# Projecting pass: normalization and turning moved one sequence ahead of the products

## The edit

`xh` and `xl` get two buffers each, and every engine's list is reordered. Before the loop, sequences 0 and 1 are both built, and sequence 0 is normalized, turned and split. In the loop over s the products of s run, with the normalization, turning and splitting of s+1 and the build of s+2 between them. GpSimd's gathers run one sequence further ahead. The instructions themselves are the same.

```diff
-        xh = sb("xh", [P, NT, T], F32R)
-        xl = sb("xl", [P, NT, T], F32R)
+        xh = [sb(f"xh{i}", [P, NT, T], F32R) for i in range(2)]
+        xl = [sb(f"xl{i}", [P, NT, T], F32R) for i in range(2)]
...
                 gather(0)
                 gather(1)
+                norm_pool(pool, nm, power, 0, 0)
+                gather(2)
                 for s in range(B):
-                    norm_pool(pool, nm, power, s, 0)
-                    if s + 2 < B:
-                        gather(s + 2)
+                    if s + 1 < B:
+                        norm_pool(pool, nm, power, s + 1, 0)
+                    if s + 3 < B:
+                        gather(s + 3)
...
 ScalarE:
                 def upper(s, c):
                     act.wait_ge(xt_psum, s * NT + c + 1)
-                    if s > 0:
-                        act.wait_ge(product_psum, s * PRODUCTS)
+                    if s > 1:
+                        act.wait_ge(product_psum, (s - 1) * PRODUCTS)
...
+                for s in range(2):
+                    for z in range(2):
+                        take_tokens(s, z)
+                        exponents(s, z)
+                        take_ext(s, z)
+                for c in range(NT):
+                    upper(0, c)
                 for s in range(B):
+                    ahead, build = s + 1 < B, s + 2 < B
                     upper_product(s, 0)
+                    if build:
+                        take_tokens(s + 2, 0)
+                        exponents(s + 2, 0)
                     upper_product(s, 1)
                     upper_product(s, 2)
+                    if build:
+                        take_ext(s + 2, 0)
+                    if ahead:
+                        upper(s + 1, 0)
+                        upper(s + 1, 1)
                     upper_product(s, 3)
+                    if build:
+                        take_tokens(s + 2, 1)
+                        exponents(s + 2, 1)
+                    if ahead:
+                        upper(s + 1, 2)
+                        upper(s + 1, 3)
                     upper_product(s, 4)
+                    if build:
+                        take_ext(s + 2, 1)
...
 VectorE:
+                def stats(s):
                     dve.wait_ge(h_built, s * 4 + 4)
                     norm_stats(dve, link, nm, built[s % 2])
+
+                def apply(s):
                     if s > 0:
                         dve.wait_ge(xt_psum, s * NT)
                     norm_apply(dve, nm, built[s % 2], x, s, 0).then_inc(x_ready, 1)
+                for s in range(2):
+                    for z in range(2):
+                        tokens(s, z)
+                        selection(s, z)
+                        take_selection(s, z)
+                    if s == 0:
+                        stats(0)
+                        apply(0)
+                for c in range(NT):
+                    lower(0, c)
+                for s in range(B):
+                    ahead, build = s + 1 < B, s + 2 < B
+                    if build:
+                        tokens(s + 2, 0)
+                    if ahead:
+                        stats(s + 1)
                     lower_product(s, 0)
+                    if ahead:
+                        apply(s + 1)
+                    if build:
+                        selection(s + 2, 0)
                     lower_product(s, 1)
+                    if build:
+                        tokens(s + 2, 1)
                     lower_product(s, 2)
+                    if build:
+                        take_selection(s + 2, 0)
+                    if ahead:
+                        lower(s + 1, 0)
+                        lower(s + 1, 1)
                     lower_product(s, 3)
+                    if build:
+                        selection(s + 2, 1)
+                    if ahead:
+                        lower(s + 1, 2)
+                        lower(s + 1, 3)
                     lower_product(s, 4)
                     take_values(s)
+                    if build:
+                        take_selection(s + 2, 1)
...
 TensorE:
+                for s in range(2):
+                    tokens(s, 0)
+                    convolution(s)
+                    selection(s, 0)
+                    tokens(s, 1)
+                    selection(s, 1)
+                for c in range(NT):
+                    turn_x(0, c)
                 for s in range(B):
-                    turn_x(s, 0)
-                    turn_x(s, 1)
-                    if more:
-                        tokens(s + 1, 0)
-                    turn_x(s, 2)
-                    turn_x(s, 3)
+                    ahead, build = s + 1 < B, s + 2 < B
                     product(s, 0)
+                    if build:
+                        tokens(s + 2, 0)
                     product(s, 1)
-                    if more:
-                        convolution(s + 1)
+                    if build:
+                        convolution(s + 2)
                     product(s, 2)
-                    if more:
-                        selection(s + 1, 0)
+                    if build:
+                        selection(s + 2, 0)
+                    if ahead:
+                        turn_x(s + 1, 0)
+                        turn_x(s + 1, 1)
                     product(s, 3)
-                    if more:
-                        tokens(s + 1, 1)
+                    if build:
+                        tokens(s + 2, 1)
+                    if ahead:
+                        turn_x(s + 1, 2)
+                        turn_x(s + 1, 3)
                     product(s, 4)
                     product(s, 5)
-                    if more:
-                        selection(s + 1, 1)
+                    if build:
+                        selection(s + 2, 1)
```

More of the change, by code:

```diff
@@ L626, in upper @@
                     act.wait_ge(xt_psum, s * NT + c + 1)
-                    if s > 0:
-                        act.wait_ge(product_psum, s * PRODUCTS)
-                    act.copy(xh[:, c], ps[X_BANKS[c % 2]][:]).then_inc(hi_ready, 1)
+                    if s > 1:
+                        act.wait_ge(product_psum, (s - 1) * PRODUCTS)
+                    act.copy(xh[s % 2][:, c], ps[X_BANKS[c % 2]][:]).then_inc(hi_ready, 1)
                 def upper_product(s, n):
@@ L637, in upper_product @@
                                    scale=wscale[:, 4:5] if m < NT else wscale[:, 1:2]).then_inc(qhi_ready, 1)
[L639 to L642, removed]
-                for s in range(B):
-                    more = s + 1 < B
-                    upper(s, 0)
-                    upper(s, 1)
-                    if more:
[L648 to L651, removed]
+                for s in range(2):
[5 more added lines that the diff above has]
+                    upper(0, c)
+                for s in range(B):
+                    ahead, build = s + 1 < B, s + 2 < B
                     upper_product(s, 0)
+                    if build:
+                        take_tokens(s + 2, 0)
+                        exponents(s + 2, 0)
                     upper_product(s, 1)
                     upper_product(s, 2)
-                    if more:
-                        exponents(s + 1, 1)
-                        take_ext(s + 1, 0)
-                    upper_product(s, 3)
-                    if more:
-                        take_tokens(s + 1, 1)
+                    if build:
[3 more added lines that the diff above has]
+                        upper(s + 1, 1)
+                    upper_product(s, 3)
+                    if build:
[4 more added lines that the diff above has]
+                        upper(s + 1, 3)
                     upper_product(s, 4)
-                    if more:
-                        take_ext(s + 1, 1)
+                    if build:
+                        take_ext(s + 2, 1)
             @block.vector
@@ L708, in lower @@
                     dve.wait_ge(hi_ready, s * NT + c + 1)
-                    dve.tensor_tensor(xl[:, c], ps[X_BANKS[c % 2]][:], xh[:, c].bitcast(F32), ALU.subtract).then_inc(lo_ready, 1)
+                    dve.tensor_tensor(xl[s % 2][:, c], ps[X_BANKS[c % 2]][:], xh[s % 2][:, c].bitcast(F32), ALU.subtract).then_inc(lo_ready, 1)
                 def lower_product(s, n):
@@ L737, in _ @@
                     norm_apply(dve, nm, built[s % 2], x, s, 0).then_inc(x_ready, 1)
-                    if more:
-                        tokens(s + 1, 0)
-                    for c in range(NT):
-                        lower(s, c)
-                    if more:
-                        selection(s + 1, 0)
+                for s in range(2):
[14 more added lines that the diff above has]
+                        stats(s + 1)
                     lower_product(s, 0)
+                    if ahead:
+                        apply(s + 1)
+                    if build:
+                        selection(s + 2, 0)
                     lower_product(s, 1)
-                    if more:
-                        tokens(s + 1, 1)
```

(50 more changed lines are left out.)

## The computation

```python
# embedding: 512 features = [tokens, softmax part, convolved tokens, softmax part]
x = emb_table[sequences] * sqrt(E) + positional_encoding
y0 = concat([x,  einsum('bjt,jk->bkt', softmax(x),  spos0)])
xc = causal_conv(x, conv_w, taps=3) + conv_b
y1 = concat([xc, einsum('bjt,jk->bkt', softmax(xc), spos1)])
h = concat([y0, y1])
# first attention's input projections, on layernorm(h)
xn = layernorm(h)
q = xn @ weight_quant(wq).T      # 512 -> 512
k = xn @ weight_quant(wk).T      # 512 -> 128
v = xn @ weight_quant(wv).T      # 512 -> 128
# then attention, spline FFN, second attention, mixture of experts
```

## The kernel as it stood

| what | value |
|---|---|
| median of three runs | 3221.66 us (3219.75 to 3224.5) |
| the profiled execution's own time | 3225.28 us |
| its span | 3223.5 us, 43903 instructions |
| busy over the span | PE 2710.5 (84%), DVE 1786.2 (55%), ACT 962.4 (30%), POOL 925.3 (29%) |
| mean granted TensorE clock | 0.894 |
| L428, the normalization's instructions (32) | first starts at 43.4 us, last at 314.0 us |
| `h<-a_built`, store of 1024 KB, x8 | 3.8 us from issue to landing |
| `q<-a_qh` and `q<-a_ql`, 256 KB each, x32 | 2.0 and 2.3 us |

### Its profile

How to read it: one execution, slowest core, us unless ns; L and a number is a source line. 1 busy time by engine, 2 the same in 40 slices (tenths; PEclk the granted TensorE clock), 3 DMA queues, 4 the chain that set the end, 5 groups by cost and what they waited for, 6 DMA issues and landing times. The chain is left out here.

```text
span 3223.5 us, 43903 instructions
## 1 busy us (share of the span) xinstructions
PE 2710.5 (84%) x14520; PEld 1669.0 (52%) x14520; DVE 1786.2 (55%) x3340; ACT 962.4 (30%) x1971; POOL 925.3 (29%) x1480
## 2 busy tenths in 40 slices
PE   4666499999999995298998599999996879999998
PEld 3555365655565553144444255555553876665443
DVE  4444577777887774378787454444441664331323
ACT  2232065555555552011111033333331102221000
POOL 1110034345434443155454122212221012221322
PEclk8787599999999996599999779999997679999998
DMA  3232323122322220222332565554443623442433
GB/s 119 111 113 106 92 49 78 47 61 71 76 56 56 71 56 14 108 91 92 144 130 105 171 149 126 132 124 118 118 107 107 232 91 126 130 128 88 134 127 118
DMA packets 145673, 336.14 MB, mean 104 GB/s; under 512 B 22409, under 2 KB 34889, under 8 KB 135122
## 3 DMA queue, kind: packets, MB, share of 16 engines
q1 hardware_dynamic: 124370, 249.92, 26.5%
q10 hardware_dynamic: 9216, 46.14, 4.2%
q0 software_dynamic: 11904, 37.76, 4.1%
HBM read 195.85 MB, written 136.31 MB: 103 GB/s over the span
## 5 line engine op out<-in xcount | busy, mean ns | idle before, releaser
L307 DVE TENSOR_REDUCE c_at_mx<-c_ps 128x1 f32<-128x512 f32 (+3 forms) x704 | 430.8, 636 | 183.1 <-PE c_ps L231 181.5
L366 ACT ACTIVATE c_at_pt<-c_ps 128x512 f32<-128x512 f32 (+1 forms) x704 | 387.4, 560 | 379.7 <-PE c_ps L250 377.5
L351 POOL TENSOR_SCALAR_AFFINE_SELECT c_at_pt<-c_at_pt 128x128 f32<-128x128 f32 (+2 forms) x704 | 243.6, 353 | 516.1 <-ACT c_at_pt L366 510.0
L307 DVE TENSOR_REDUCE b_at_mx<-b_ps 128x1 f32<-128x512 f32 (+3 forms) x352 | 219.7, 640 | 309.2 <-PE b_ps L231 308.5
L1585 PE MATMUL l_ps<-l_wqkv,l_xt 128*128 128x512 f32 x768 | 354.0, 614 | 5.4 <-ACT l_xt L1417 5.4
L231 PE MATMUL c_ps<-c_at_k,c_at_q 96*128 96x512 f32 (+3 forms) x1024 | 356.3, 402 | 0.0
L250 PE MATMUL c_ps<-c_at_q,c_at_k 98*128 98x512 f32 (+1 forms) x704 | 312.0, 444 | 27.1 <-DMA c_at_q<-c_at_mxl 19.6
L366 ACT ACTIVATE b_at_pt<-b_ps 128x512 f32<-128x512 f32 (+1 forms) x352 | 195.4, 560 | 365.1 <-PE b_ps L254 354.6
L351 POOL TENSOR_SCALAR_AFFINE_SELECT b_at_pt<-b_at_pt 128x128 f32<-128x128 f32 (+2 forms) x352 | 125.5, 358 | 510.8 <-ACT b_at_pt L366 510.6
L1585 PEld LDWEIGHTS l_ps<-l_wqkv,l_xt 128*128 128x128 f32 x768 | 146.8, 197 | 179.2 <-issue 165.2
L228 PE MATMUL c_ps<-c_mask_b,c_ident_b 128*128 128x128 bf16 (+2 forms) x704 | 187.5, 266 | 46.8 <-DVE c_weigh L1054 46.8
(11 more groups left out here) (299 smaller groups left out, 4855.8 us busy)
## 6 DMA issues: line engine op xcount, KB each, us to landing
c_at_q<-q SPq DMA_DIRECT2D x192, 128.0 KB, 3.3
b_at_q<-q SPq DMA_DIRECT2D x96, 256.0 KB, 5.2
b_at_k<-k SPq DMA_DIRECT2D x96, 256.0 KB, 5.8
ye<-m_ye SPq DMA_DIRECT2D x72, 256.0 KB, 2.0
m_h<-h SPq DMA_DIRECT2D x16, 1024.0 KB, 7.1
h<-a_built SPq DMA_DIRECT2D x8, 1024.0 KB, 3.8
q<-a_qh SPq DMA_DIRECT2D x32, 256.0 KB, 2.0
q<-a_ql SPq DMA_DIRECT2D x32, 256.0 KB, 2.3
```

Source lines behind the costliest of these rows:

```text
L307: dve.tensor_reduce(to, of, AX.X, ALU.max, negate=True).then_inc(at.max, 1)
L351: pool.affine_select(diagonal, diagonal, [[0, len(heads)], [1, P]], ALU.is_ge, 0.0, base=0, channel_multiplier=-1).then_inc(at.kept, 1)
L366: act.activation(at.pt[:, x % RING, 0:w], ps[at.t_banks[x % len(at.t_banks)]][:, 0:w], ACT.Exp).then_inc(at.probs, 1)
```

## On the chip

Faster: a run takes 2.7% less time than it did.

| | before | after |
|---|---|---|
| median, us | 3222.01 (3219.75 to 3224.5) | 3134.43 (3132.86 to 3135.72) |
| ratio | | 0.9727, 95% interval 0.9714 to 0.9739 |
| span of the profiled execution, us | 3223.5 | 3133.9 |
| mean granted TensorE clock | 0.894 | 0.903 |
| first key product begins (L813, L839), us | 52.69 | 68.32 |

The gain is 87.6 us, and the projecting pass ends 87.5 us earlier; the rest of the kernel is 2 us apart. The time was gained inside the pass.

A forecast was written before the change was run, and what follows sets the result against it. TensorE's in-order waiting, not its work, was taken to bound the projecting pass. Gains of 65 and 20 us less 16 made 69, taken as 67, giving 3155 us, 8 times in 10 between 3136 and 3180.

The forecast's parts named there:

- the size of the steady sequence's gain: Projecting pass: a steady sequence was to fall from 38.3 to about 27.5 us, 65 us over six sequences.
- TensorE's waits are the limit, and two of them go: Projecting pass: TensorE's in-order waits bound it; those for normalized x and its low half, 10.2 us a sequence, should go.
- VectorE's statistics and apply lengthen TensorE's wait for the selection copy by 1.5 us: Steady sequence: the selection wait, 2.8 us, stays and grows 1.5 us because VectorE runs statistics and apply in that stretch.
- The clock gives back 2.5 us: Steady sequence: ten key-product matmuls and the slowed turns speed up at a better granted clock, about 2.5 us.
- The sum: Whole pass: 65 us from six sequences plus 20 from the seventh minus 16 gives 69 us, taken as 67.
- The seventh sequence without a build: 20 us: Seventh sequence of the pass: no build left, so 18 us instead of 38, 20 us more gained.
- A second build before the first product: 14 to 17 us: Before the pass's first product: it waits for a second build of 14 to 17 us, which nothing overlaps.
- The 1 MB store of `built` collides with its next use: 2 us off: Projecting pass: the store, 3.8 us to landing, starts just before ScalarE wants that buffer; net gain cut from 69 to 67.
- The other side, engines' lists in series at 38 us a sequence: Projecting pass: VectorE's and ScalarE's lists keep 38 us a sequence, second build adds 14 us: 3236 us; slower given 0.03.

## Review

### Why the prediction was wrong: the right waits, a steady sequence sized 2.4 us too long

The main cause of the 87.6 us gained is TensorE's idle time in the projecting pass and the low clock that followed it. In a steady sequence TensorE was idle 13.0 us and is now idle 3.0, and its own unchanged work takes 22.1 us instead of 25.5, so that the sequence fell from 38.5 to 25.1 us. The forecast was 3155 us with a range from 3136 to 3180; measured were 3134.4, 1.6 us below the range.

The step that failed is the size of the steady sequence's gain: the forecast took off 10.8 us, and it was 13.4. Of the 2.6 us between, 1.3 are idle time (a longer selection wait that did not come), 0.9 the clock, and 0.4 rounding.

- *TensorE's waits are the limit, and two of them go.* Right. The waits for the normalized x and for its low half, 7.1 and 3.1 us a sequence, are gone. With the build and the normalization ahead but the turns left at the head of their own sequence, the kernel took 3169.4 us and a sequence 29.1, so building and normalizing earlier is 9.4 of the 13.4 us and turning earlier 4.0.
- *VectorE's statistics and apply lengthen TensorE's wait for the selection copy by 1.5 us.* Wrong: that wait is 3.0 us a sequence against 2.8 before. Some 4.9 us of work was put ahead of the copy, but VectorE had been idle for 7.2 us between the low half of x and the copy in the sequence read (6.0 us for ScalarE's upper halves, 1.2 for the convolution), and the work went into such time. It left little room: with the statistics run twice, 2.5 us more, TensorE's idle time grew by 1.7 us a sequence and the kernel took 3168.2 us.
- *The clock gives back 2.5 us.* Too small; TensorE's busy time fell by 3.4. The forecast priced ten matmuls of 512 columns at 0.43 instead of 0.24 us apart, some 1.9 us, and left 0.6 for the turns. By groups, the key and q products gave about 1.6 us, the turns of x 1.4 (21.9 to 13.3 us busy in six sequences) and those of the tokens 0.4, so the turns were the part priced too low. Eight turns took 1.97 us after the wait and 1.04 without it, and there are two such groups in a sequence. With matmuls on constant weights put into the two waits of the kernel before, and its order unchanged, the clock was 1.00 and the kernel 28.5 us faster, 3.1 us a sequence in the pass: the idle stretches did cause the low clock. The page "TensorE: Matmul & The Clock Gate" of the Trainium skill, section "What's actually happening", has the engine at 1.2 GHz after idling and at 2.4 GHz once busy; this trace agrees, with 512 columns 0.43 us apart after a wait and 0.23 later.
- *The sum.* 10.2 + 2.5 - 1.5 is 11.2, and 10.8 was used. The six sequences gained 80.8 us and not 65, 15.8 of the error of 20.6; the eighth gained 2.2 that were not counted, and the 2 us taken off for the store are nearly all of the rest.
- *The seventh sequence without a build: 20 us.* The difference is right, 20.1, in part by luck: both of its ends, 38 and 18 us, were some 1.3 too high (36.8 and 16.7).
- *A second build before the first product: 14 to 17 us.* Right, 15.6. In it TensorE waits 7.6 us for the second sequence's tokens, and the 5 us after it run at a granted clock of 0.50.
- *The 1 MB store of `built` collides with its next use: 2 us off.* ScalarE does wait for it four times, 1.9 us in all, but no wait of TensorE ends there, so nothing shows that it cost the kernel time.
- *The other side, engines' lists in series at 38 us a sequence.* It did not happen; VectorE is busy 102.8 of 150.4 us.

The range was drawn too close to the sum for terms that all leaned one way: the one loss inside the steady sequence was rounded up, the clock and the small gains down.

Two things stay open. The later stages, whose programs are the same, took 2880 to 2896 us in the six profiled kernels, which is why the experiments are read inside the pass; what moves them was not tried. And where the clock falls after waits of 1 to 2 us, and where it doesn't, is not explained by anything here: after a wait of 1.93 us it fell, after one of 1.96 us it didn't.

### What to carry to other kernels

Price a long idle stretch of TensorE twice: its length, and the extra time of whatever runs behind it, turns and small matmuls included, not only the large products. Price work that is moved ahead of another engine's wait against the idle time of the engine that gets it, and not by its length: 4.9 us moved here lengthened the wait by 0.2. An in-order engine's wait for a chain of other engines (here build, statistics, apply) can be hidden by starting the chain one stage earlier; here that first step brought 9.4 of 13.4 us. After that, the engine that feeds the next wait had little slack: 2.5 us added to it cost 3.4.

### What the runs showed of the hardware

- Filling two waits a sequence with matmuls on constant data, writing banks that are overwritten anyway, raised the granted clock of the six steady sequences from 0.83 to 1.00 and ended the pass 23.3 us earlier (the kernel 28.5), with the other engines' chains that TensorE waits for unchanged.
- The low clock can also follow a short wait, and the length of that wait alone doesn't tell when. After 1.93 us of waiting, TensorE ran 4 us at 0.57 though it was busy throughout; after 1.96 us it stayed at 1.00; and after 1.10 us it ran 3.3 us at 0.51.
